# An adapter kernel whose x rows and y rows share four buffers in turn

**Profile.** One profiled execution on the slowest core, in us unless ns is written; L12 is line 12 of the kernel. 1 busy time (PEld: TensorE's weight loads), 2 busy tenths in 40 slices (PEclk: granted clock), 3 DMA queues, 4 the chain that ended last, 5 costly groups with the idle time before them and its releaser, 6 DMA issues.

```text
span 1460.9 us, 32884 instructions
## 1 busy us (share of the span) xinstructions
PE 1411.0 (97%) x6154; PEld 1159.7 (79%) x6155; DVE 1192.1 (82%) x1438; ACT 776.1 (53%) x2058; POOL 142.0 (10%) x212
## 2 busy tenths in 40 slices
PE   4899999999999999999999999999999999999994
PEld 3677888888888888888888777788888888888883
DVE  4678888888888888888888888888888888888884
ACT  3355555555555555555555455555555555555553
POOL 0675000000000000000000467100000000000000
PEclk9999999999999999999999999999999999999997
DMA  8887565565565555655556787565565565565542
GB/s 216 228 250 227 190 202 191 189 199 190 190 198 187 194 194 188 200 189 192 200 188 193 227 238 240 192 194 194 187 201 190 186 206 188 186 200 191 191 165 86
DMA packets 210734, 286.85 MB, mean 196 GB/s; under 512 B 25440, under 2 KB 156640, under 8 KB 210720
## 3 DMA queue, kind: packets, MB, share of 16 engines
q1 hardware_dynamic: 205088, 272.79, 58.4%
q0 software_dynamic: 5632, 13.90, 3.6%
HBM read 185.93 MB, written 100.66 MB: 196 GB/s over the span
## 4 chain that ended last, share of the span: by engine, by line
PE 83%; DVE 5%; DMA 4%; DVEq 3%; issue 3%; SPq 2%; ACT 0%; ACTq 0%
PE p_up L556 14%; PE p_up L557 14%; PE p_up L558 14%; PE p_down L558 14%; PE p_down L556 14%; PE p_down L557 14%; DVEq L170 2%; DMA h_quad<-h_dram 2%; DVE y L477 1%; DMA h_dram<-h 1%; DVE y L496 1%; DMA out<-y 1%; DMA x_nat<-in_L_cond_W_up 1%; SPq L235 1%; DVE hT_lo L502 1%
## 5 line engine op out<-in xcount | busy, mean ns | idle before, releaser
L556 PE MATMUL p_down<-wd_hi,xT_hi 128*128 x1024 | 401.5, 392 | 17.4 <-DVE xT_lo L449 17.4
L556 PE MATMUL p_up<-wu_hi,hT_hi 128*128 x1024 | 402.1, 393 | 14.6 <-DVE hT_lo L502 14.6
L557 PE MATMUL p_down<-wd_lo,xT_hi 128*128 x1024 | 400.8, 391 | 0.0
L558 PE MATMUL p_down<-wd_hi,xT_lo 128*128 x1024 | 400.5, 391 | 0.0
L557 PE MATMUL p_up<-wu_lo,hT_hi 128*128 x1024 | 400.1, 391 | 0.0
L558 PE MATMUL p_up<-wu_hi,hT_lo 128*128 x1024 | 399.9, 391 | 0.0
L477 DVE SCALAR_TENSOR_TENSOR y<-p_up,x_nat 128x1024 f32<-128x1024 f32 x128 | 156.7, 1224 | 198.0 <-PE p_up L558 166.9
L354 ACT ACTIVATE hT_hi<-p_hT 128x512 fp32r<-128x512 f32 x128 | 76.7, 599 | 429.4 <-DVE p_hT L488 429.4
L556 PEld LDWEIGHTS p_down<-wd_hi,xT_hi 128*128 128x128 f32 x1024 | 193.8, 189 | 60.7 <-issue 20.2
L556 PEld LDWEIGHTS p_up<-wu_hi,hT_hi 128*128 128x128 f32 x1024 | 193.1, 189 | 60.6 <-issue 20.9
L364 ACT ACTIVATE xT_hi<-xT_raw 128x1024 fp32r<-128x1024 f32 x127 | 134.9, 1062 | 177.7 <-DVE xT_raw L444 99.2
(11 more groups left out here) (65 smaller groups left out, 813.9 us busy)
## 6 DMA issues: line engine op xcount, KB each, us to landing
x_quad<-in_x SPq DMA_DIRECT2D x512, 128.0 KB, 2.8
x_nat<-in_x SPq DMA_DIRECT2D x128, 512.0 KB, 3.5
out<-y SPq DMA_DIRECT2D x128, 512.0 KB, 2.7
h_dram<-h SPq DMA_DIRECT2D x128, 256.0 KB, 2.0
h_quad<-h_dram SPq DMA_DIRECT2D x512, 64.0 KB, 2.8
w_raw<-in_L_cond_W_down POOLq DMA_DIRECT2D x64, 64.0 KB, 4.5
w_raw<-in_L_cond_W_up POOLq DMA_DIRECT2D x64, 64.0 KB, 3.2
params<-in_L_cond_b_up POOLq DMA_DIRECT2D x3, 512.0 KB, 6.2
```

Source lines behind the costliest of these rows:

```text
L556: pe.matmul(dst, a_hi, w_hi, start=first, stop=False)
L557: pe.matmul(dst, a_hi, w_lo, start=False, stop=False)
L558: return pe.matmul(dst, a_lo, w_hi, start=False, stop=last)
```

**Starting point.**

| what | value |
|---|---|
| time, median of 3 | 1461.64 us |
| the profiled execution's own time | 1462.87 us |
| its span | 1460.9 us |
| TensorE (PE) busy | 1411.0 us (97%) |
| VectorE (DVE) busy | 1192.1 us (82%) |
| ScalarE (ACT) busy | 776.1 us (53%) |
| PE waits for xT_lo ahead of p_down | 17.4 us, 4 times, longest 7.9 |
| PE waits for hT_lo ahead of p_up | 14.6 us, 12 times, longest 4.0 |
| out<-y, 512 KB, issue to landing | 2.7 us (median) |
| x_nat<-in_x, 512 KB, issue to landing | 3.5 us (median) |
| h_quad<-h_dram, 64 KB each, issue to landing | 2.8 us (median) |

**Reference program.**

```python
h  = einsum('bsh,bhk->bsk', x, W_down[role]) + b_down[role]   # H=1024 -> K=512
h  = gelu(h, approximate=False)
u  = einsum('bsk,bkh->bsh', h, W_up[role]) + b_up[role]       # K=512 -> H=1024
y  = x + u
yn = (y - mean(y)) * rsqrt(var(y) + 1e-5)                     # over the last axis
return yn * gamma[role] + beta[role]
```

**Modification.** x and y share four buffers, `row[0..3]`. y overwrites x in place. The load of x goes behind the loads of `h_quad` and the store of y in SyncE's step, and waits for the store that last used its buffer (for the first four sequences: for the split of the weight piece that was in it) where it waited for `y_ready`, or at the start for all eight pieces. VectorE no longer waits for a store before it writes y. The loops hold four steps where they held two, with eight steps ahead of them (six before).

```diff
-    HEAD = 6
+    HEAD = 8
+    RING = 4
...
-        x_nat = [sb(f"x_nat{i}", [P, H]) for i in range(2)]
-        y = [sb(f"y{i}", [P, H]) for i in range(2)]
+        row = [sb(f"row{i}", [P, H]) for i in range(RING)]
...
+        def turn(i, k, d):
+
+            return 4 * i + 16 * ((k + d) // RING), (k + d) % RING
...
             for i in range(first, HEAD):
-                body(i - i % 2, i % 2)
-            with eng.Fori(HEAD, B - 2, 2) as i:
-                body(i, 0)
-                body(i, 1)
-            for i in range(B - 2, last + 1):
-                body(i - i % 2, i % 2)
+                body(i - i % RING, i % RING)
+            with eng.Fori(HEAD, B - RING, RING) as i:
+                for k in range(RING):
+                    body(i, k)
+            for i in range(B - RING, last + 1):
+                body(i - i % RING, i % RING)
...
-                b, _, par = seq(i, k, -1)
-                if live(b):
-                    n = look_up(sp, NUMBER, b, 0, B - 1)
-                    if late(b, 2):
-                        sp.wait_ge(y_ready, b - 1)
-                    else:
-                        sp.wait_ge(first_split, FD + FU)
-                    sp.dma_start(x_nat[par][:, :], x[bass.ds(n, 1), :, :].rearrange("o t h -> (o t) h")).then_inc(
-                        nat_loaded[par], 16)
                 b, _, _ = seq(i, k, -1)
                 if live(b):
                     sp.wait_ge(h_stored, 16 * b + 16)
...
-                b, _, par = seq(i, k, -4)
-                if live(b):
+                b, _, _ = seq(i, k, -4)
+                if live(b):
+                    ring = turn(i, k, -4)[1]
                     n = look_up(sp, NUMBER, b, 0, B - 1)
                     sp.wait_ge(out_ready, b + 2)
-                    sp.dma_start(out[bass.ds(n, 1), :, :].rearrange("o t h -> (o t) h"), y[par][:, :]).then_inc(
-                        stored[par], 16)
+                    sp.dma_start(out[bass.ds(n, 1), :, :].rearrange("o t h -> (o t) h"), row[ring][:, :]).then_inc(
+                        stored[ring], 16)
+                b, _, _ = seq(i, k, -1)
+                if live(b):
+                    ring16, ring = turn(i, k, -1)
+                    n = look_up(sp, NUMBER, b, 0, B - 1)
+                    if late(b, RING):
+                        sp.wait_ge(stored[ring], ring16)
+                    else:
+                        sp.wait_ge(first_split, FD + FU - RING + ring + 1)
+                    sp.dma_start(row[ring][:, :], x[bass.ds(n, 1), :, :].rearrange("o t h -> (o t) h")).then_inc(
+                        row_loaded[ring], 16)
...
+                    y = row[turn(i, k, -3)[1]]
                     dve.wait_ge(up_done, b + 2)
                     dve.wait_ge(x_plus_bias, b + 1)
-                    if late(b, 2):
-                        dve.wait_ge(stored[par], half16)
-                    dve.scalar_tensor_tensor(y[par][:, :], p_up[par][:, :], 1.0, x_nat[par][:, :], ALU.mult, ALU.add,
+                    dve.scalar_tensor_tensor(y[:, :], p_up[par][:, :], 1.0, y[:, :], ALU.mult, ALU.add,
                                              accum_out=ysum[:, par:par + 1]).then_inc(y_ready, 1)
```

More of the change, by code:

```diff
@@ L42, in adapter_kernel @@
     FC, PC = H, H // 2
-    assert T == P and B <= P and B % 2 == 0 and B >= 10 and R == 3
+    assert T == P and B <= P and B % 4 == 0 and B >= 16 and R == 3
     HC = H // P
@@ L123, in adapter_kernel @@
         order_in_psum, table_ready = sem("order_in_psum"), sem("table_ready")
-        first_raw = [sem(f"first_raw{i}") for i in range(4)]
+        first_raw = [sem(f"first_raw{i}") for i in range(RING)]
         first_hi, first_split = sem("first_hi"), sem("first_split")
@@ L129, in adapter_kernel @@
         quad_loaded = [sem(f"quad_loaded{i}") for i in range(2)]
-        nat_loaded = [sem(f"nat_loaded{i}") for i in range(2)]
-        stored = [sem(f"stored{i}") for i in range(2)]
+        row_loaded = [sem(f"row_loaded{i}") for i in range(RING)]
+        stored = [sem(f"stored{i}") for i in range(RING)]
         x_transposed, x_hi_ready, x_lo_ready = sem("x_transposed"), sem("x_hi_ready"), sem("x_lo_ready")
@@ L158, in pipeline, with look_up @@
             for i in range(first, HEAD):
-                body(i - i % 2, i % 2)
-            with eng.Fori(HEAD, B - 2, 2) as i:
-                body(i, 0)
-                body(i, 1)
-            for i in range(B - 2, last + 1):
-                body(i - i % 2, i % 2)
-        def look_up(eng, row, b, least, most):
-            at = row * B + b
+                body(i - i % RING, i % RING)
[4 more added lines that the diff above has]
+                body(i - i % RING, i % RING)
+        def look_up(eng, line, b, least, most):
+            at = line * B + b
             src = table[0:1, at:at + 1] if isinstance(b, int) else table[0:1, bass.ds(at, 1)]
@@ L188, in load_first @@
             def load_first(n):
-                buf = (y + x_nat)[n % 4]
-                if n >= 4:
-                    sp.wait_ge(first_split, n - 3)
+                buf = row[n % RING]
+                if n >= RING:
+                    sp.wait_ge(first_split, n - RING + 1)
                 for q in range(NQ):
@@ L196, in load_first @@
                         dst = buf[BLK * q:BLK * q + BLK, 0:FC].rearrange("p (c k) -> p c k", c=w)
-                        sp.dma_start(dst, wd_view[R - 1, q, :, n * w:n * w + w, :]).then_inc(first_raw[n % 4], 16)
+                        sp.dma_start(dst, wd_view[R - 1, q, :, n * w:n * w + w, :]).then_inc(first_raw[n % RING], 16)
                     else:
                         sp.dma_start(buf[BLK * q:BLK * q + BLK, 0:FC], wu_view[R - 1, q, :, n - FD, :]).then_inc(
-                            first_raw[n % 4], 16)
+                            first_raw[n % RING], 16)
             for n in range(EARLY):
@@ L250, in _ @@
             pipeline(sp, body, -1, B + 3)
-            for par in range(2):
-                sp.wait_ge(stored[par], 16 * (B // 2))
+            for ring in range(RING):
+                sp.wait_ge(stored[ring], 16 * (B // RING))
         @block.gpsimd
@@ L321, in first_piece @@
         def first_piece(n):
-            buf = (y + x_nat)[n % 4][:, 0:FC]
-            count = 16 * NQ * (n // 4 + 1)
+            buf = row[n % RING][:, 0:FC]
+            count = 16 * NQ * (n // RING + 1)
             if n < FD:
@@ L337, in round_first @@
                 buf, hi, lo, count = first_piece(n)
-                act.wait_ge(first_raw[n % 4], count)
+                act.wait_ge(first_raw[n % RING], count)
                 act.activation(hi, buf, ACT.Copy).then_inc(first_hi, 1)
@@ L357, in body @@
                     act.wait_ge(mean_ready, b + 1)
-                    act.activation(p_sq[:, :], y[par][:, :], ACT.Square, bias=neg_mean[:, par:par + 1],
+                    act.activation(p_sq[:, :], row[turn(i, k, -3)[1]][:, :], ACT.Square, bias=neg_mean[:, par:par + 1],
                                    accum_out=sqsum[:, par:par + 1]).then_inc(squared, 1)
@@ L421, in _ @@
             dve.tensor_copy(order_cols[0:B, NUMBER:NUMBER + 1], iota_col[0:B, :])
-            for row, col, scale, offset in ((WEIGHTS_AT, slot_col, HC * K, 0), (PARAMS_AT, slot_col, PARAMS, 0),
+            for line, col, scale, offset in ((WEIGHTS_AT, slot_col, HC * K, 0), (PARAMS_AT, slot_col, PARAMS, 0),
                                             (WHEN_SPLIT, step_col, DN + UN, 1), (WHEN_LOADED, step_col, 16, 16)):
-                dve.tensor_scalar(order_cols[0:B, row:row + 1], col[0:B, :], float(scale), float(offset), ALU.mult, ALU.add)
+                dve.tensor_scalar(order_cols[0:B, line:line + 1], col[0:B, :], float(scale), float(offset), ALU.mult, ALU.add)
             dve.tensor_scalar(onehot[0:B, :], iota_row[0:B, :], rank[0:B, :], None, ALU.is_equal).then_inc(order_ready, 1)
@@ L468, in body @@
                     when_loaded = look_up(dve, WHEN_LOADED, b, 16, 16 * R)
-                b, half16, par = seq(i, k, -3)
+                b, _, par = seq(i, k, -3)
                 if live(b):
+                    y = row[turn(i, k, -3)[1]]
                     dve.wait_ge(up_done, b + 2)
                     dve.wait_ge(x_plus_bias, b + 1)
-                    if late(b, 2):
-                        dve.wait_ge(stored[par], half16)
-                    dve.scalar_tensor_tensor(y[par][:, :], p_up[par][:, :], 1.0, x_nat[par][:, :], ALU.mult, ALU.add,
+                    dve.scalar_tensor_tensor(y[:, :], p_up[par][:, :], 1.0, y[:, :], ALU.mult, ALU.add,
                                              accum_out=ysum[:, par:par + 1]).then_inc(y_ready, 1)
@@ L492, in body @@
                 if live(b):
+                    y = row[turn(i, k, -4)[1]]
                     dve.wait_ge(scaled, b + 1)
                     dve.wait_ge(rstd_ready[NEWTON], b + 1)
-                    dve.scalar_tensor_tensor(y[par][:, :], y[par][:, :], rstd[NEWTON][:, par:par + 1],
```

(11 more changed lines are left out.)

**Forecast.** The prediction took TensorE to bound the kernel where the change acts, with nothing to gain in the steady state. Only the head's gain counted: 1461.6 - 3.2 = 1458.4 us, range 1454.5 to 1462.5.

**Effect.** Run time stayed within half a per cent, down by 0.48%.

The kernel after the change takes 1454.8 us (median of 8 runs, 1453.26 to 1457.99) against 1462.25 us (median of 8) before; the ratio is 0.9952, with a 95% interval of 0.994 to 0.9964. The profiled execution took 1454.7 us, its span 1452.8 us.

What follows compares the result with a forecast made beforehand.

Steps and rivals of the forecast that it cites:

- The steady state has nothing to give: Steady state, 200 to 700 us: TensorE is busy for all 500.00 us, so row-buffer changes cannot shorten it.
- Only the head can give time back: Head, where TensorE still waits: the only place to gain, put at 3.2 us; a new wait could cost some.
- DVE loses a wait that was already met: nothing: Steady state, VectorE (DVE): its dropped wait was already met, so losing it changes nothing.
- Half of 6.4 us in the head: Head, SyncE's queue: h_quad, now ahead of x, comes forward 0 to 6.4 us (37.70 - 31.3); half taken, 3.2 us.
- The way to the slower side: Where weights load: store of h lands late behind y and x; TensorE waits 14.6 us more, about 1473 us; slower 0.13.

**Why the prediction was right in direction and wrong in cause.**

The forecast was 1458.4 us, faster by 3.2 us, gained in the head. The kernel was faster by about 7 us (1462.25 to 1454.8 us), at the low end of the range (1454.5), and none of it came from the head. That the time fell inside the range was luck: the 3.2 us were looked for where the profile shows no gain, and more than twice as much came from places that the prediction had put at nothing.

**The main cause.** Two parts of the change free VectorE in the two stretches where GpSimd loads and splits weights: it no longer waits for the store of y two sequences back, and its loop ends half as often. At TensorE's pace a step takes 10.88 us. Over that, the two stretches (33 steps) cost 10.35 us before and 0.91 after, the second alone 7.43 and 0.69. With the loops of four steps alone the kernel took 1458.4 us against 1461.0 beside it, and the second stretch cost 3.38 us. With loops of four, the shared buffers and x loaded in its old place, taking away the wait brought 1458.3 us down to 1455.2 and the second stretch from 1.95 to 0.32; with x loaded in its new place 1456.6 became 1454.8 us and 2.99 became 0.69. So by the times the fewer ends of rounds are worth about 2.6 us and the wait 1.8 to 3.1; by the second stretch, one profile each, 4.1 and 1.6 to 2.3. The times alone would not settle it: the interval of the loops' ratio ends at 0.9999, and the intervals with and without the wait touch or overlap. The traces name both. In the kernel before, three y between 815 and 850 us start within 0.1 us of the landing of the store that they wait for, after 6.7 us of idle time. Two more start only when VectorE's sequencer, after the end of a round, has done its look-ups. Where its room is gone in every step, the ends of rounds make 28 us: the kernel before with the load of x moved behind the store of y took 1486.1 us with loops of two and 1458.0 with loops of four.

**"The steady state has nothing to give": held.** From sequence 19 to 72 both kernels take 576.64 us. **"Only the head can give time back": did not hold.** Of the 14.6 us that TensorE waited for hT_lo before, 1.5 and 4.8 us lay between 60 and 200 and between 815 and 950 us, beside GpSimd's loads; both are gone.

**"DVE loses a wait that was already met: nothing": this is the step that failed.** It was priced with the median landing of the store, 2.7 us, out of the quiet steady state. Early in the second loading the first three stores of y landed 7.5, 7.5 and 5.6 us after their issue, and in the steady state the next y in the same buffer is formed 5.7 to 6.4 us after that issue. The profile puts five waits of VectorE between 815 and 950 us down to the store, 11.0 us in all. In the first three, 6.7 us, y starts with the landing; in the last two the store had landed 0.6 and 0.8 us before, and the look-ups were the last. The Trainium skill, "DMA: Bandwidth & Descriptors", section "Issuing engines are not separate DMA queues", says that transfers issued by GpSimd and by SyncE run on the same DMA engines and interleave; the trace agrees: from 200 to 815 us, with no such loads, no store of y took over 3.0 us, and beside GpSimd's loads one took up to 7.5.

**Why VectorE cannot absorb it there.** In the steady state VectorE waits 1.2 to 1.6 us for TensorE in every step, and that is its room. In the loading stretches its instructions take longer when they meet GpSimd's splitting. VectorE's scaling of y in the kernel before, 1.28 us in the steady state:

```profile
831.02 2.31 DVE L537 SCALAR_TENSOR_TENSOR y<-y,neg_mean,params 128x1024 f32<-128x1024 f32 x1
```

GpSimd at the same time:

```profile
830.19 2.06 POOL L283 TENSOR_TENSOR wd_lo<-w_raw,wd_hi 128x512 f32 x1 [0.17 <-POOL wd_hi L281]
```

The Trainium skill, "SBUF — State Buffer", section "SBUF: two separate sides", says that a VectorE operation with two SBUF inputs and a GpSimd operation that reads SBUF take a shared pair of ports in turns, the later one blocked; the trace agrees, 2.31 us against 1.28. Where the room is used up, what a late store or the end of a round adds on VectorE can reach TensorE, and there TensorE waits for hT_lo. The changed kernel has these long instructions too (2.31 us at most), and TensorE does not wait.

**The loops of four steps were not priced at all.** The prediction has no term for them. With the load of x moved behind the store of y, loops of two and two buffers each, the kernel took 1486.1 us, every second step 11.2 to 11.5 us long; the same with loops of four took 1458.0 us. In the long steps the chain of waits shows 0.42 us at the loop's own line and then the look-ups, in which VectorE's sequencer reads numbers from SBUF. One look-up took 1.04 us against 0.31 usually, but look-ups of up to 1.03 us occur with loops of four as well, where the steps take 10.88 us. What makes up the 0.42 us is open. Why the move makes VectorE's step with loops of two too long even in the quiet state, where the kernel before still fits, wasn't tried. All engines' loops were lengthened at once, so a part that another engine's loop has in the 2.6 us isn't ruled out.

**"Half of 6.4 us in the head": not there.** The prediction took h_quad to be held by the load of x, which waits for the last weight piece. With that wait gone, h_quad, the load of h in quarters, went out at 36.92 us in place of 37.70, because it then waited 5.7 us for its own store of h. It landed 4.1 us earlier (VectorE read it at 42.27 in place of 46.37), but the next store of h, now issued 2.8 us behind the load of x where it had been 9.1, took 9.2 us until its h_quad could go, 42.26 to 51.47 (5.4 before), and VectorE waited 6.1 us for that store to land (2.3 before). Then TensorE stood, waiting 4.7 us for xT_lo, and its clock fell. TensorE in the kernel after, in two stretches of 4 us (busy, clock as a share of 2.4 GHz, DMA share, GB/s):

```profile
52.00:56.00 4.00, 0.00 (x0) 0.96 0.51 138
56.00:60.00 4.00, 3.77 (x11) 0.61 0.84 246
```

Before, TensorE was busy for 2.54 us of the first of these, and the clock stayed at 1.00. The 0.61 is a mean between the clock's two levels, 1.2 and 2.4 GHz. So the kernel after was 1.67 us late when VectorE added the bias to h of sequence 3 (63.53 us). The head is also not the same in every run: with VectorE's wait for the store put back, which first acts later than this, the same order had that instruction at 60.57 us. Over all eight kernels it came at 60.6 to 65.4 us with the load of x moved and at 61.9 to 66.0 with it in its old place. A gain of 3 us there can't be read from one profile.

**The way to the slower side** that the prediction named, a store of h that lands late behind y and x, is there in part: its median landing went from 2.0 to 4.0 us. VectorE waited for it once in the loading stretch, 1.0 us, and TensorE not at all there. **The move of the load of x**, which the prediction spent most of its words on, gave nothing that shows: with x in its old place and the rest of the change the kernel took 1455.2 us, against 1454.8.

**What to carry to other kernels.**

A wait that is met in the quiet state is to be priced in the busiest stretch: compare the longest time to landing, not the median, with the distance from the issue to the next use of the buffer. When an engine off the critical path has a little over one microsecond of room in each step, the ends of its loop's rounds belong in the sum, and a longer loop body is a change of its own that wants a run of its own. To find where two kernels part, follow the starts of one instruction that every step has; here it put the whole gain into 33 of 128 steps.

**What the runs showed of the hardware.**

The end of a round in VectorE's loop cost up to 0.6 us (steps of 11.48 and 10.87 us in turn), 0.42 us of it ahead of the first look-up, and 28 us over the run in the kernel where it had become the bound. A look-up of a number from SBUF into a register took VectorE's sequencer 0.31 us at the median and up to 1.5 us while weights were loaded. A 512 KB store landed in 2.6 to 3.0 us from 200 to 815 us and in up to 7.5 us beside GpSimd's loads. TensorE had no work from 52 to 56 us in the kernel after; its granted clock, 0.96 there, averaged 0.61 over the next 4 us.
